# Two-layer graph attention with a streamed adjacency: loads of 2 MB in place of 1 MB

**Profile.** How to read it: one execution, slowest core, us unless ns; L and a number is a source line. 1 busy time by engine, 2 the same in 40 slices (tenths; PEclk the granted TensorE clock), 3 DMA queues, 4 the chain that set the end, 5 groups by cost and what they waited for, 6 DMA issues and landing times.

```text
span 1154.7 us, 17647 instructions
## 1 busy us (share of the span) xinstructions
PE 849.0 (74%) x4400; PEld 619.5 (54%) x4400; DVE 712.1 (62%) x3443; ACT 594.0 (51%) x1746; POOL 654.2 (57%) x663
## 2 busy tenths in 40 slices
PE   2785797787877787787778778786345278888886
PEld 0452254455455454565455555455345278888786
DVE  7234457656764667657764777766623766666675
ACT  2772356766676667666666656765433122221221
POOL 1000543444345457574557777777776777777773
PEclk9886568888888878878887887876576586666777
DMA  9999999999999999999999999992122233333331
GB/s 297 417 340 368 408 400 402 405 382 399 407 386 399 386 399 401 393 388 372 408 405 389 382 377 386 402 347 46 40 46 60 43 72 71 69 72 72 72 77 45
DMA packets 86432, 324.21 MB, mean 281 GB/s; under 512 B 16862, under 2 KB 41793, under 8 KB 53568
## 3 DMA queue, kind: packets, MB, share of 16 engines
q1 hardware_dynamic: 49328, 277.65, 60.9%
q0 software_dynamic: 20544, 37.49, 12.6%
q10 hardware_dynamic: 16464, 7.98, 2.7%
HBM read 316.02 MB, written 12.85 MB: 285 GB/s over the span
## 4 chain that ended last, share of the span: by engine, by line
PE 24%; DMA 22%; POOL 20%; issue 12%; ACT 11%; DVE 8%; SPq 2%; ACTq 1%; POOLq 0%; DVEq 0%
DMA ring<-adj 21%; PE ps_code L1044 10%; POOL shared L575 8%; POOL ring L575 7%; PE ps_sum L974 3%; PE ps_sum L979 3%; POOL shared L542 2%; ACT shared L728 2%; POOL ring L561 1%; PE ps_sum L970 1%; ACT shared L665 1%; PE ps_h L934 1%; ACT code_sb L691 1%; ACT turned_dist L784 1%; PE ps_sum L976 1%
## 5 line engine op out<-in xcount | busy, mean ns | idle before, releaser
L542 POOL DMA_INDIRECT shared<-table,idx_all x320 | 320.6, 1002 | 374.2 <-DVE idx_all L1730 281.5
L1044 PE MATMUL ps_code<-ring,fold_w 128*128 128x512 fp8e5 x1024 | 346.3, 471 | 104.5 <-DMA ring<-adj 96.2
L1044 PEld LDWEIGHTS ps_code<-ring,fold_w 128*128 128x128 fp8e5 x1024 | 105.3, 115 | 244.1 <-issue 200.4
L561 POOL DMA_INDIRECT early_buf<-table,idx_all x96 | 107.2, 1117 | 34.5 <-issue 27.1
L1675 DVE COPY keys<-ps_h 128x2 f32<-128x2 f32 x32 | 5.1, 160 | 193.1 <-PE ps_h L1003 193.1
L575 POOL DMA_INDIRECT shared<-table,idx_all x100 | 99.7, 997 | 34.5 <-issue 34.5
L575 POOL DMA_INDIRECT ring<-table,idx_all x88 | 85.4, 970 | 26.8 <-issue 26.8
L705 ACT ACTIVATE pick<-shared 128x1024 f32<-128x1024 uint8 x64 | 67.1, 1048 | 62.1 <-PE ps_sum L979 62.1
L979 PE MATMUL ps_sum<-shared,pick 128*128 128x128 f32 x384 | 75.5, 330 | 26.1 <-ACT shared L738 26.1
L713 ACT ACTIVATE score<-score 128x34 f32<-128x34 f32 (+3 forms) x64 | 17.2, 269 | 148.0 <-DVE score L1311 147.7
L954 PEld LDWEIGHTS ps_move<-prob,pick 128*128 128x128 f32 x512 | 80.1, 232 | 24.5 <-DVE prob L1345 18.8
(11 more groups left out here) (224 smaller groups left out, 2003.3 us busy)
## 6 DMA issues: line engine op xcount, KB each, us to landing
ring<-adj SPq DMA_DIRECT2D x256, 1024.0 KB
shared<-table,idx_all POOLq DMA_INDIRECT x420, 2.6
table<-tab ACTq DMA_DIRECT2D x16, 264.0 KB, 15.1
out<-x_sb SPq DMA_DIRECT2D x32, 128.0 KB, 2.0
table<-tab ACTq DMA_DIRECT2D x27, 132.0 KB, 10.0
ring<-table,idx_all POOLq DMA_INDIRECT x124, 2.6
early_buf<-table,idx_all POOLq DMA_INDIRECT x96
table<-tab SPq DMA_DIRECT2D x5, 132.0 KB, 2.1
```

The costliest lines, as they stand in the source:

```text
L542: nc.gpsimd.indirect_dma_start(to, None, tables[0][0:N, :], bass.IndirectOffsetOnAxis(ap=idx_all[:, 2 * m + s, k:k + 1], axis=0), bounds_c ...
L561: nc.gpsimd.indirect_dma_start(early_rows(e)[:, k, t, :], None, tables[1][0:seen * 2 * P, :], bass.IndirectOffsetOnAxis(ap=idx_all[:, p.fi ...
L1044: done = nc.tensor.matmul(ps_code[:, s, :], fold_w[:, fold, :], ring8[:, slot, k, :, 0], start=(fold == 0), stop=(fold == FOLDS - 1))
```

**Old kernel.**

| what | value |
|---|---|
| median of 3 runs | 1159.72 us (1157.82 to 1163.98) |
| profiled execution, its own time | 1156.41 us |
| span of the profiled execution | 1154.7 us |
| busy: TensorE matmuls, VectorE, ScalarE, GpSimd | 849.0, 712.1, 594.0, 654.2 us |
| queue of the adjacency (q1) | 277.65 MB in 49328 packets, 60.9% of the 16 engines' span |
| chain that ended last, largest entry | DMA ring<-adj 21% |

**Task.**

```python
# x: (8192, 128) float32; adj: (8192, 8192) int32, 0 or 1, symmetric, with the diagonal,
# about 3 ones to a row; D = 128
h = jnp.maximum(_layernorm(x, axis=-1), 0.0)
x = x + _L0_gnn_ref(h, adj, L0_gnn_weight, L0_gnn_weight_a1, L0_gnn_weight_a2)
h = jnp.maximum(_layernorm(x, axis=-1), 0.0)
x = x + _L1_gnn_ref(h, adj, L1_gnn_W, L1_gnn_a)

# layer 0, one head:
h = jnp.matmul(xx, weight)
e = jax.nn.leaky_relu(jnp.matmul(h, weight_a1) + jnp.matmul(h, weight_a2).T, negative_slope=ALPHA)
attention = jax.nn.softmax(jnp.where(adj_hat > 0, e, -jnp.inf), axis=-1)
h_prime = jnp.matmul(attention, h)

# layer 1, four heads of 32:
e = f_src[:, :, None] + f_dst[:, None, :]
e = jnp.where(e > 0, e, NEG_SLOPE * e)
alpha = softmax of e where adj != 0, over the columns
out = jnp.einsum('hij,jhd->ihd', alpha, Wh).reshape(n, OUT_DIM)
```

**Modification.** Two neighbouring quarters of a row tile are loaded by one transfer of 2 MB into two neighbouring slots, and a half of the ring has one semaphore instead of two. A load waits until both quarters that its two slots held have been folded. Loads are half as many; each partition's part of one is 16 KB contiguous instead of 8 KB. The folds, their order and all else on the engines stay as they are.

```diff
--- before.py
+++ after.py
@@ -118,7 +118,7 @@
     x_pt = x.rearrange("(t p) d -> p t d", p=P)
     out_pt = out.rearrange("(t p) d -> p t d", p=P)
     table_pt = [t[0:N, :].rearrange("(t p) d -> p t d", p=P) for t in tables]
-    adj_tq = adj.rearrange("(g s p) (q c) -> g s q p c", s=2, p=P, q=QUARTERS)
+    adj_th = adj.rearrange("(g s p) (h c) -> g s h p c", s=2, p=P, h=2)
 
     with ExitStack() as ctx:
         def sb(name, shape, dt=F32):
@@ -300,7 +300,7 @@
         wt_copied = sem("wt_copied")
         wa_in_psum = sem("wa_in_psum")
         w_ext_ready = sem("w_ext_ready")
-        adj_landed = [sem(f"adj_landed{j}") for j in range(RING)]
+        adj_landed = [sem(f"adj_landed{j}") for j in range(RING // 2)]
         adj_folded = sem("adj_folded")
         folds_ready = sem("folds_ready")
         code_copied = sem("code_copied")
@@ -435,12 +435,12 @@
 
             def load_pair(g, first):
 
-                for j in range(2 * QUARTERS):
-                    slot = j % RING
-                    if not (first and j < RING):
-                        sp.wait_ge(adj_folded, 2 * QUARTERS * g + j - RING + 1)
-                    sp.dma_start(ring[:, slot, :],
-                                 adj_tq[g, j // QUARTERS, j % QUARTERS]).then_inc(adj_landed[slot], 16)
+                for j in range(QUARTERS):
+                    half = j % 2
+                    if not (first and j < 2):
+                        sp.wait_ge(adj_folded, 2 * QUARTERS * g + 2 * j - RING + 2)
+                    sp.dma_start(ring[:, 2 * half:2 * half + 2, :].rearrange("p r c -> p (r c)"),
+                                 adj_th[g, j // 2, half]).then_inc(adj_landed[half], 16)
 
             load_pair(0, True)
             with sp.Fori(1, NG) as g:
@@ -1037,7 +1037,7 @@
                 if q == 0 and buffer_used:
                     pe.wait_ge(code_copied, 2 * g + s - 1)
                     pe.sem_inc(pe_passed, 1)
-                pe.wait_ge(adj_landed[slot], 16 * (2 * QUARTERS // RING * g + j // RING + 1))
+                pe.wait_ge(adj_landed[slot // 2], 16 * (2 * QUARTERS // RING * g + j // RING + 1))
                 pe.sem_inc(pe_passed, 1)
                 for k in range(PER_Q):
                     fold = PER_Q * q + k
```

**Outcome.** Run time went up by 9.3%.

The kernel with the change takes 1269.16 us (1265.09 to 1269.78), against 1161.85 us for the kernel before in the same comparison: a ratio of 1.0932, 95% interval 1.0895 to 1.0969. It is 9.3% slower.

What follows compares the result with a forecast made beforehand. The prediction took the DMA transfers to bound the kernel where the change acts. A step of 25.7 us against 23.6 us, an excess of 2.1 us over about 25 steps, adds 52 us: 1212 us, range 1168 to 1260 us.

Steps and rivals of the forecast that it cites:

- The bound: From 400 to 600 us the adjacency queue fills 89.1% and the gathers 9.6% of the sixteen engines; nothing is left.
- The mechanism: Folds 2, 3 and folds 6, 7 use the same ring half; its cycle, 25.2 us against 23.6 us, sets the step.
- the sum for one step: Cycle of the half of folds 2, 3, 6, 7: 2 x (5.9 + 1.7) + 3.8 + 6.2 = 25.2 us.
- 0.5 us for overlaps: 25.2 us was called a floor, as TensorE is not always there at landing and transfers overlap; 25.7 us taken.
- The waits from a half's last fold to its next first one: Per 2 MB load: about 5.9 us of transfer beside the gathers plus an estimated 1.7 us of fixed delay.
- the hold of folds 6 and 7: Folds 6 and 7, around the sums, from 437.73 to about 443.9 us in the kernel before: 6.2 us.
- The hold of folds 2 and 3: Folds 2 and 3 from 427.27 to about 431.1 us in the kernel before: 3.8 us.
- The excess per step: A step of eight folds was to take 25.7 us against 23.6 us, an excess of 2.1 us.
- The number of steps: The excess was to hold for about 25 steps, the first having less work between the folds: +52 us.
- The way to the other side: Fold pairs close sooner, gathers fill holes, 16 KB packets save 1.7% of the adjacency's 703 us: near 1148 us; faster 0.08.
- the forecast of at most about 30 us: For release alone and landing alone in pairs, each forecast at 1160 to 1190 us; rival above 1240 us, no chance given.

**Why the prediction was right in its direction and wrong in its size.**

The main cause: with two loads of 2 MB the queue has too little asked for, and runs empty while TensorE works between the two folds of a half (the hold) and in the delay behind the release. The schedule alone makes the whole loss: the kernel with loads of 1 MB that were issued and awaited in pairs took 1264.25 us (1.0936 of the kernel before), the one with 2 MB loads 1269.16 us (1.0932). The DMA engines show where it goes: busy 1.00 of the stream before, 0.89 after, and 0.11 of the 803.7 us from 85.0 to 888.7 us are 88 of the 108.6 us by which the span grew. In a step of eight folds they rest 3.0 us and not at all before (means of 26 steps), 1.5 us of it in the two holds and 1.5 us behind the two releases. Most of what is left is that the transfers of a step fill them for 24.2 us against 23.6 us before; why is open.

- The bound was read rightly. The prediction said that the transfers bound the stream and that a late fold costs nothing while three loads are queued. The kernel before with its eighth fold moved ahead of the sums bears it out: 1160.63 us against 1161.23 us.
- The mechanism was right: one half of the ring, that of folds 2, 3 and of folds 6, 7, sets the step, by two landings and two holds. The chain of waits of the kernel after is just that loop.
- What failed is the size of the sum for one step: 25.2 us, taken as 25.7 us with 0.5 us for overlaps, where 26 steps measured 27.17 us on average. Two terms were too small. The waits from a half's last fold to its next first one were put at 7.6 us each, a fixed delay read from a 128 KB store and the transfer at the queue's rate; they measured 8.02 and 8.22 us, of which about 0.3 us is SyncE's issue and TensorE's start, which the sum had left out. And the hold of folds 6 and 7 was put at 6.2 us, from one step of the kernel before that happened to be short: the mean was 7.03 us before the change and 7.07 us after. The hold of folds 2 and 3, put at 3.8 us, measured 3.84 us.
- The excess per step was thus 27.17 - 23.44 = 3.7 us and not 2.1. The number of steps was a little low as well: the prediction let the excess hold for 25 steps, because the early ones have less work between the folds. The 26 steps give 97 us and the five before them 8 us, the two ends of the stream take 2 us back, and from first to last fold it is 103.2 us. 2.1 x 25 = 52 became 103.
- TensorE's clock fell, but the hold of folds 6 and 7 did not grow by it, and giving the clock back gained little. In one step the engine sat idle for 4.1 us until the load landed and then ran for 4.8 us at a granted clock of 0.50, the 1.2 GHz level, and the clock stayed at 1.00 through the hold of folds 6 and 7 in 1 of 26 steps after the change and in 12 before. The Trainium skill, "TensorE: Matmul & The Clock Gate", section on HAM oscillation, tells of loops whose DMA waits make TensorE start at the low clock each time; the trace agrees in that step, fold 6 taking 1.87 us behind the wait against 1.06 us at the full clock. The mean hold is still the same in both kernels, as before the change TensorE also waits in it for ScalarE, 0.88 us on average, and after it not at all. With matmuls on constants filling TensorE's wait, the clock stayed up through 20 of the 26 holds and the mean hold fell to 5.44 us, but the waits for the loads grew to 8.95 and 8.50 us, and the kernel took 1262.16 us, 0.5% less by the ratios, whose intervals overlap. What sets the landing once the hold is short stays open.
- The way to the other side, 16 KB pieces that cost less, didn't come: 2.65 us of transfer for 1 MiB, and 2.63 us with pieces of 8 KB. The Trainium skill, "DMA: Bandwidth & Descriptors", section Bandwidth, has larger transfers come nearer to the peak (its rule is at least 1 MiB each; its sizes were measured with transfers issued from GpSimd). These runs show no gain from 1 MB to 2 MB: with the same release and landing in pairs the two took 1.0936 and 1.0932 of the kernel before.

Two parts make the loss. Releasing two slots at a time alone cost 37 us (1194.45 against 1157.38 us), waiting for both quarters to land alone 45 us (1202.58 us), and the two together 107 us. Both single costs came out above the forecast of at most about 30 us. It had counted 4.7 to 4.8 us for each landing, as if the other half asked for nothing; the waits measured 6.4 to 8.1 us on average. In both the DMA engines are busy 0.98 of the stream, at 375 and 368 GB/s instead of 390. Of the 1.2 and 1.5 us that a step takes longer there, 0.5 and 0.9 us are transfers that fill the engines for longer, with a cause that stays open; only both parts together make the engines rest for long. With fold 7 moved ahead of the sums the change took 1222.89 us: 40% of the loss went with the sums out of the hold (1.0932 to 1.0557), and there one load took 10.25 us to land; the other half's loads were on the way beside it, but that this is the reason was only argued.

**What to carry to other kernels.**

In a ring of fixed size, a larger load is paid for in depth: count how many bytes are asked for at the worst moment, while a slot is held, and compare them with delay plus hold, each in the new schedule. Here 2 MB were 5.3 us of transfer against a hold of 7.1 us on average and a delay of, by estimate, 1 to 2 us (the fixed part of a 128 KB store is about 1.7 us, and the queue stood nearly still, at 19 GB/s, in the microsecond behind a release). Read such a hold from many steps and not from one: the one read here was 0.8 us short of the mean. A ring with a third half of 2 MB, which would test the depth directly, was not run. If loads must be large, put the work that uses one buffer together and the other work behind it. The Trainium skill, "Trainium Kernel Development and Optimization", Best Practices, says to double-buffer so that DMA and compute overlap; the ring of two halves does that and is 9.3% slower than four slots that hold the same bytes.

**What the runs showed of the hardware.**

- A load of 2 MB landed 7.3, 7.6 and 8.0 us after its issue in the stretch shown, and 10.25 us after it in a step of the kernel with fold 7 ahead of the sums.
- A wait of 4.1 us before fold 6 was followed by 4.8 us at 0.50 of the clock; with the wait partly filled by 24 small matmuls the clock stayed at 1.00 through the hold in 20 of 26 steps, against 1 of 26 without them.
- A DMA share near 1.00 doesn't mean the full rate: with the release in pairs it was 0.99 at 379 GB/s, with the landing in pairs 0.98 at 365 GB/s, in the kernel before 1.01 at 394 GB/s (400 to 600 us).
